# Splitting the probabilities in SBUF and turning them by DMA for tiles 0, 1 and 11 too, and a new order at both ends of attention

### What does this kernel compute?

```python
def attention(x, kv_c, Wq, w_kc_q, w_kc_kv, W_qr, W_kr, Wo):      # x is layernormed
    q_big = einsum(q_hk, w_kc_q)
    scores = einsum(q_big @ W_qr, kv_rope @ W_kr)
    attn = softmax(scores, axis=-1)
    ctx_c = einsum('bhsl,bld->bhsd', attn, kv_rope)
    return einsum('bhsd,hkd->bshk', ctx_c, w_kc_kv).reshape(b, s, H * K) @ Wo.T
def bit_linear(x, w, b):
    scale_x = 127 / clip(max(abs(x), -1), 1e-5)
    x_dq = clip(round(x * scale_x), -128, 127) / scale_x
    gamma_w = clip(mean(abs(w)), 1e-5)
    w_dq = clip(round(w / gamma_w), -1, 1) * gamma_w
    return x_dq @ w_dq.T + b
x = x + tanh(g_xattn) * attention(layernorm(x), ...)
y = layernorm(x)
x = x + tanh(g_ffn) * bit_linear(silu(bit_linear(y, gate_w, gate_b)) * bit_linear(y, val_w, val_b), out_w, out_b)
```

### Which lines change?

Tiles 0, 1 and 11 join TURNED. In steps 0 and 1 TensorE computes both halves of the scores ahead of the values product that stood between them; ScalarE exponentiates before it copies the high parts of the last values, and the sums of step 1 move behind the exponentials and the normalised tile 3. The transposes of tile 0 are issued in step 1. At the other end the work on the feed-forward biases moves from steps 14 and 15 to steps 11 and 12, and the clips and roundings of the last weights move behind the softmax; the first feed-forward tile waits for each ternary weight piece by itself. The biases are no longer divided by the weight scale: GpSimd multiplies the rows that they meet by its inverse, with one more small operation per tile. Buffers for Wo's transposes are reassigned.

```diff
--- before.py
+++ after.py
@@ -55,7 +55,8 @@
 NU = 8
 GATE, VAL, OUT = range(NM)
 MATS = (GATE, OUT, VAL)
-TURNED = (2, 3, 12, 13)
+TURNED = (0, 1, 2, 3, 11, 12, 13)
+RECYCLED = {10: 2, 11: 2, 12: 8, 13: 8, 14: 10, 15: 10}
 
 
 def build(nc, x, ctx_kv, g_x, g_f, Wq, Wcq, Wckv, Wqr, Wkr, Wo, gw, gb, vw, vb, ow, ob, cos_t, sin_t, out):
@@ -96,7 +97,7 @@
         wo_sb = XA[:, :, :].rearrange("p t n -> p (t n)").rearrange("p (m n) -> p m n", m=DM)
         T_sb = raf[:, 0:4096].rearrange("p (h n) -> p h n", h=H)
         W_sb = raf[:, 4096:8192].rearrange("p (h n) -> p h n", h=H)
-        woT = [raf[:, i:i + 512] for i in 2 * (8192, 8704, 0, 512, 1024, 1536) + (0, 512, 8192, 8704)]
+        woT = [raf[:, i:i + 512] for i in (8192, 8704, *range(0, 4096, 512), 8192, 8704, 2048, 2560, 3072, 3584)]
 
         prob = raf[:, 0:2048].rearrange("p (s n) -> p s n", s=2)
         probT = raf[:, 2048:4096].bitcast(F16).rearrange("p (s t j n) -> p s t j n", s=2, t=2, j=NJ)
@@ -125,7 +126,7 @@
         xqr = raf[:, 4096:4736].bitcast(BF16).rearrange("p (s n) -> p s n", s=2)
         xq = xqr[:, :, 0:D]
         xqT = raf[:, 4736:5376].bitcast(BF16).rearrange("p (s m n) -> p s m n", s=2, m=DM + 1)
-        rcol = xqr[:, :, D:D + P].rearrange("p s (g k) -> p s g k", g=4)
+        rcol = xqr[:, :, D:D + P].rearrange("p s (m g k) -> p s m g k", m=2, g=2)
         xm = xn
         absolute = xn.bitcast(BF16)
 
@@ -159,8 +160,7 @@
         spare_act = sb("spare_act", [P, 1], F32)
         below1 = sb("below1", [P, 1], F32)
         below2 = sb("below2", [P, 1], F32)
-        unit = sb("unit", [P, 1], F32)
-        rest = sb("rest", [P, 2, 2], F32)
+        rest = sb("rest", [P, 3, 2], F32)
         hm = sb("hm", [P, 2, 3], F32)
         ah = sb("ah", [P, 2, 8], F32)
 
@@ -221,7 +221,7 @@
         f_hs, f_hr, f_hq, f_o, f_res, f_x2, f_x3 = (sem(n) for n in ("f_hs", "f_hr", "f_hq", "f_o", "f_res", "f_x2", "f_x3"))
         l_hT = [[sem(f"l_hT{s}{q}") for q in range(2)] for s in range(2)]
         f_hl, f_xb, f_tob, f_r, f_r0 = sem("f_hl"), sem("f_xb"), sem("f_tob"), sem("f_r"), sem("f_r0")
-        s_low, s_unit, s_b0, s_b16, s_brow = sem("s_low"), sem("s_unit"), sem("s_b0"), sem("s_b16"), sem("s_brow")
+        s_low, s_b0, s_b16, s_brow = sem("s_low"), sem("s_b0"), sem("s_b16"), sem("s_brow")
 
         x_t = x.rearrange("b (t p) d -> b p t d", p=P)
         out_t = out.rearrange("b (t p) d -> (b t) p d", p=P)
@@ -334,6 +334,13 @@
                 for k in range(2):
                     sp.dma_start_transpose(out=probT[:, t % 2, k], in_=prob_parts(t)[:, k, :]).then_inc(l_p[t % 2], 16)
 
+            def turn_xq(t, s):
+                sp.wait_ge(f_xq, t + 1)
+                if old(t, 2):
+                    sp.wait_ge(f_v, NC * t - NC)
+                sp.wait_ge(f_r, 6 * t + 6)
+                sp.dma_start_transpose(out=xqT[:, s, :, :], in_=xqr[:, s, :]).then_inc(l_xT[s], 16)
+
             load_sums(0)
             for t in range(NT):
                 if 3 <= t + 1 < NT:
@@ -347,11 +354,15 @@
                         load_unit(unit_p, MATS[t // TB - 1], i, t % 2, t % TB // 2, l_up)
                         if t > TB:
                             turn_terns(t - 1, i)
+                        if t == NT - 1 and i == 0:
+                            turn_xq(0, 0)
+                if t == 1:
+                    turn_parts(0)
                 if t + 1 < NM * TB:
                     load_sums(t + 1)
-                if t - 1 in TURNED:
+                if t > 1 and t - 1 in TURNED:
                     turn_parts(t - 1)
-                if t == NM * TB - 1:
+                if t == NM * TB - 2:
                     sp.wait_ge(a_pv, NT // 2)
                     for g in range(4):
                         half = (gb, vb)[g // 2].rearrange("(a q f n) -> f a q n", a=1, q=2, f=2)[g % 2]
@@ -375,14 +386,6 @@
                     sp.wait_ge(f_x3, t - NT + 4)
                 sp.dma_start(out_t[t], XA[:, t, :]).then_inc(l_out[k], 16)
 
-            def turn_xq(t, s):
-                sp.wait_ge(f_xq, t + 1)
-                if old(t, 2):
-                    sp.wait_ge(f_v, NC * t - NC)
-                sp.wait_ge(f_r, 5 * t + 5)
-                sp.dma_start_transpose(out=xqT[:, s, :, :], in_=xqr[:, s, :]).then_inc(l_xT[s], 16)
-
-            turn_xq(0, 0)
             for i in range(2):
                 sp.wait_ge(u_tern, 2 * (NT - TB) - 1 + i)
                 turn_terns(NT - 1, i)
@@ -424,12 +427,13 @@
                     pool.tensor_scalar(nm[:, s, :], mv[:, s, 0:1], rs[:, s, :], -1.0, ALU.mult, ALU.mult).then_inc(a_nm, 1)
 
             def attend(t, s):
-                if t < NT - 2:
+                if t < NT - 2 and t != 1:
                     rstd(t + 2, s)
+                if t == 0:
+                    rstd(3, 1)
                 if t == NT - 2:
                     pool.wait_ge(a_xn, NT)
                     rstd2(0, 0)
-                    rstd2(1, 1)
                 pool.wait_ge(a_rec, t + 1)
                 p = prob[:, s, :].rearrange("p (h l) -> p h l", h=H)
                 pool.tensor_tensor(p, p, rsum[:, s, :].unsqueeze(2).to_broadcast((P, H, L)), ALU.mult).then_inc(a_prob, 1)
@@ -444,14 +448,14 @@
                 pool.wait_ge(f_am, 3 * t + 3)
                 if old(t, 2):
                     pool.wait_ge(l_xT[s], 16 * i)
+                pool.tensor_tensor(rest[:, 0, :], gam[:, 2, 0:2], am[:, s, 2:3].to_broadcast((P, 2)), ALU.mult).then_inc(f_r, 1)
                 for k in range(3):
-                    left = am[:, s, 2:3] if k == 0 else rest[:, s, k - 1:k]
-                    pool.tensor_tensor(rcol[:, s, :, k:9:3], left.unsqueeze(2).to_broadcast((P, 4, 3)),
-                                       ones[:, 0:12].rearrange("p (g n) -> p g n", g=4), ALU.mult).then_inc(f_r, 1)
+                    pool.wait_ge(f_r, 6 * t + 2 * k + 1)
+                    pool.tensor_tensor(rcol[:, s, :, :, k:9:3], rest[:, k, :].unsqueeze(2).unsqueeze(3).to_broadcast((P, 2, 2, 3)),
+                                       ones[:, 0:12].rearrange("p (m g n) -> p m g n", m=2, g=2), ALU.mult).then_inc(f_r, 1)
                     if k < 2:
-                        pool.wait_ge(f_r, 5 * t + 2 * k + 1)
-                        pool.tensor_tensor(rest[:, s, k:k + 1], left, rcol[:, s, 0, k:k + 1], ALU.subtract).then_inc(f_r, 1)
-                        pool.wait_ge(f_r, 5 * t + 2 * k + 2)
+                        pool.wait_ge(f_r, 6 * t + 2 * k + 2)
+                        pool.tensor_tensor(rest[:, k + 1, :], rest[:, k, :], rcol[:, s, :, 0, k], ALU.subtract).then_inc(f_r, 1)
 
             rstd(0, 0)
             rstd(1, 1)
@@ -462,6 +466,7 @@
                     pool.wait_ge(f_r0, 1)
                 attend(t, t % 2)
                 if t == NT - 2:
+                    rstd2(1, 1)
                     inverse_rows(0, 0, 0)
 
             def add_outcome(t):
@@ -529,8 +534,8 @@
             def wo_copy(h):
 
                 act.wait_ge(woT_done, h + 1)
-                if h >= 6:
-                    act.wait_ge(v_done, (h - 6) // 2 * 2 + (4 if h in (12, 13) else 2))
+                if h in RECYCLED:
+                    act.wait_ge(v_done, RECYCLED[h])
                 act.activation(woT[h], B45[h % 2][:, :], ACT.Copy).then_inc(woT_copied, 1)
 
 
@@ -638,9 +643,8 @@
 
                 if n == 0:
                     act.wait_ge(l_b, 64)
-                    act.wait_ge(s_unit, 3)
-                    act.activation(bias, bias, ACT.Copy, scale=unit[:, :]).then_inc(s_b0, 1)
-                act.wait_ge(s_b0, n + 1)
+                else:
+                    act.wait_ge(s_b0, 1)
                 act.activation(bias16, bias, ACT.Copy).then_inc(s_b16, 1)
 
             def sums(t, s):
@@ -652,42 +656,46 @@
 
                 if t == 1:
                     x_high(2, 0)
-                if t == 1:
-                    v_high_part(NJ - 1, 1)
-                if t and t < NM * TB:
+                if 1 < t < NM * TB:
                     sums(t, s)
                 if t:
                     prob_high(t - 1, 1 - s)
+                if t == 1:
+                    unit_sum(0, GATE, 1, 1)
+                if t == NT - 1:
+                    x_integers(0, 0, 0)
+                act.wait_ge(a_sub, t + 1)
+                act.activation(prob[:, s, :], prob[:, s, :], ACT.Exp, scale=scl[:, 2:3]).then_inc(a_exp, 1)
                 if t == NT - 1:
                     tern(t - 1, 1)
-                act.wait_ge(a_sub, t + 1)
-                act.activation(prob[:, s, :], prob[:, s, :], ACT.Exp, scale=scl[:, 2:3]).then_inc(a_exp, 1)
                 if t == 0:
-                    v_high_part(NJ - 1, 0)
+                    v_high_part(NJ - 2, 1)
+                if t == 1:
+                    v_high_part(NJ - 1, 1)
                 if t < NT - 2:
                     normal(t + 2, s)
                     if t:
                         x_part(t + 2)
                 if t == 0:
-                    sums(0, 0)
-                if t == NT - 2:
```

(70 more changed lines are left out.)

### What did one profiled run look like?

How to read it: one execution, slowest core, us unless ns; L and a number is a source line. 1 busy time by engine, 2 the same in 40 slices (tenths; PEclk the granted TensorE clock), 3 DMA queues, 4 the chain that set the end, 5 groups by cost and what they waited for, 6 DMA issues and landing times.

```text
span 480.7 us, 7115 instructions
## 1 busy us (share of the span) xinstructions
PE 463.6 (96%) x2344; PEld 229.8 (48%) x2358; DVE 394.8 (82%) x730; ACT 299.4 (62%) x429; POOL 123.4 (26%) x183
## 2 busy tenths in 40 slices
PE   7998999999799999999999998999999999999996
PEld 7776784433344444544554443344444444444442
DVE  2388687656868999999999998999998989888783
ACT  3665997655754888888866766544555544555440
POOL 0000000002222222222333231234544444443510
PEclk9999999999999999999999999999999999999999
DMA  9997000047566999999969854142443344433424
GB/s 264 336 391 301 1 0 1 0 164 278 184 207 174 230 268 226 288 241 240 259 155 210 184 149 76 37 80 57 96 100 79 81 94 91 93 82 80 101 68 109
DMA packets 120381, 73.00 MB, mean 152 GB/s; under 512 B 96160, under 2 KB 102816, under 8 KB 119840
## 3 DMA queue, kind: packets, MB, share of 16 engines
q1 hardware_dynamic: 119520, 72.31, 57.8%
q10 hardware_dynamic: 832, 0.33, 0.3%
HBM read 45.61 MB, written 4.19 MB: 104 GB/s over the span
## 4 chain that ended last, share of the span: by engine, by line
PE 57%; DVE 26%; ACT 10%; issue 4%; DMA 2%; POOL 1%; ACTq 0%; DVEq 0%; POOLq 0%
PE B L986 21%; PE B L1011 10%; DVE RA L1176 7%; PE B L870 5%; PE B L839 4%; ACT RA L603 3%; PE B L897 3%; PE B L925 3%; DVE ssum L1258 3%; DVE RA L1168 3%; PE B L978 2%; ACT RA L610 2%; DVE smax L1230 1%; PE B L781 1%; PE B L762 1%
## 5 line engine op out<-in xcount | busy, mean ns | idle before, releaser
L986 PE MATMUL B<-GA,RA 128*128 128x512 bf16 x512 | 116.2, 380 | 0.0
L925 PE MATMUL B<-VA,RA 128*128 128x512 f16 x384 | 85.5, 379 | 2.4 <-DVE RA L1168 2.4
L897 PE MATMUL B<-GA,RA 128*128 128x512 f16 x384 | 86.2, 379 | 1.1 <-DVE RA L1251 1.1
L986 PEld LDWEIGHTS B<-GA,RA 128*128 128x128 bf16 x512 | 47.5, 98 | 59.9 <-issue 7.3
L711 ACT ACTIVATE GA<-B,unscale 128x512 f32<-128x512 f32 x64 | 43.1, 685 | 34.3 <-PE B L986 30.6
L897 PEld LDWEIGHTS B<-GA,RA 128*128 128x128 f16 x384 | 37.1, 98 | 48.2 <-issue 5.0
L925 PEld LDWEIGHTS B<-VA,RA 128*128 128x128 f16 x384 | 37.4, 98 | 45.9 <-issue 3.4
L1011 PE MATMUL B<-VA 128*128 128x512 bf16 x242 | 56.8, 379 | 1.8 <-DMA VA<-VA 1.0
L1323 DVE SCALAR_TENSOR_TENSOR VA<-B,unscale,GA 128x512 f32<-128x512 f32 x64 | 47.0, 746 | 13.2 <-PE B L986 10.8
L435 POOL TENSOR_TENSOR RA<-RA,rsum 128x1024 f32<-128x1024 f32 x16 | 36.2, 2262 | 82.6 <-DVE rsum L1262 82.6
L1011 PEld LDWEIGHTS B<-VA 128*128 128x128 bf16 x256 | 25.0, 98 | 31.5 <-DVE XA L1371 1.5
(11 more groups left out here) (138 smaller groups left out, 689.1 us busy)
## 6 DMA issues: line engine op xcount, KB each, us to landing
RA<-L_ffn_gate_w SPq DMA_DIRECT2D x16, 512.0 KB, 4.6
RA<-L_ffn_out_w SPq DMA_DIRECT2D x16, 512.0 KB, 4.7
RA<-L_ffn_val_w SPq DMA_DIRECT2D x16, 512.0 KB, 4.8
VA<-L_xattn_Wq SPq DMA_DIRECT2D x4, 1024.0 KB, 12.7
XA<-L_xattn_Wo SPq DMA_DIRECT2D x4, 1024.0 KB, 13.6
XA<-x SPq DMA_DIRECT2D x4, 1024.0 KB, 9.6
out<-XA SPq DMA_DIRECT2D x16, 256.0 KB, 2.2
VA<-L_xattn_w_kc_q SPq DMA_DIRECT2D x4, 384.0 KB, 5.0
```

Of the source, the lines that this page charges most:

```text
L897: mm = pe.matmul(B01[:, half, :], xnT[:, s, xp, m, :], GA[:, gp, m, b, 512 * half:512 * half + 512], start=(n == 0), stop=(n == 3 * DM - 1))
L925: mm = pe.matmul(B45[s][:, :], probT[:, s, pp, j, :], VA[:, b, vp, j, :], start=(j == 0 and n == 0), stop=(j == NJ - 1 and n == 2))
L986: mm = pe.matmul(bank, xqT[:, s, m, :], w[:, c // 2, 2 * (c % 2):2 * (c % 2) + 2, :, m, :], start=(first and m == 0), stop=(not first and ...
```

### How fast was the old version?

| | us |
|---|---|
| time, median of 3 runs | 482.33 (481.79 to 482.45) |
| the profiled execution: its own time | 482.51 |
| span of its trace | 480.7 |
| PE busy | 463.6 (96%) |
| DVE busy | 394.8 (82%) |
| ACT busy | 299.4 (62%) |
| POOL busy | 123.4 (26%) |

### What happened to the run time?

New time over old: 1.0076, so slower.

The kernel became slower: 485.07 us (median of ten runs, 483.85 to 488.29) against 481.97 us before on the same chip, a ratio of 1.0076 (95% interval 1.0055 to 1.0096). The forecast was 477.1 us.

What follows compares the result with a forecast made beforehand. TensorE was taken to set the pace through attention. Gains of 3.2 + 2.5 + 2.0 = 7.7 us, less a 2.5 us charge, left 5.2 us: 482.3 - 5.2 = 477.1 us, range 474.0 to 480.6 us.

Steps and rivals of the forecast that it cites:

- charge for new waits inside attention: In attention: 2.5 us charged for the wait for tile 1's turned parts and bias work in VectorE's fullest steps.
- Removed turns and idle time at the start: Start of attention: TensorE loses turns of 1.07 and 1.10 us and 2.5 us idle time, 4.7 us gained.
- The late parts of tile 1: Near attention's start: loads and sums delay tile 1's turned parts, so its mix waits 2 to 4 us.
- Tile 11: In attention: taking tile 11's turn of eight transposes off TensorE saves about as much as tile 0's or 1's.
- The end of attention: Last mixes, which waited 0.81 and 1.62 us for VectorE's low parts, start about 2 us sooner.
- the sum: Whole kernel: removed turns 3.2, idle time at the start 2.5 and earlier last mixes 2.0, 7.7 us in all.
- GpSimd's extra operation: One more small GpSimd operation per tile: said to be off the path, with no time charged.
- The strongest counter-case: Tile 1's parts: wait exceeds 7.7 us, delay enters SyncE's order, about 484 us; slower by over 0.2%: chance 0.05.

### Why was the prediction wrong?

The main cause of the slower kernel is one small load, that of the feed-forward's output bias. SyncE issues it behind the transposes of the last ternary weights, the change rounds those weights later, and VectorE waited 4.88 us for the load at the start of the feed-forward. The prediction failed where it took for granted that a lead at the end of attention reaches the end of the kernel; its charge for new waits inside attention was also too small, 2.5 us where 5.5 us were lost.

**Removed turns and idle time at the start: right in size, with luck in it.** The prediction counted 4.7 us for the turns of tiles 0 and 1 and the idle time around them. The first mix of attention began 4.51 us sooner (128.39 against 132.90 us). But 0.54 us of that was there when the first scores began (105.03 against 105.57 us), which was in no term. And TensorE's idle time up to that mix fell by 1.2 us instead of 2.5 us (1.66 against 2.83 us), as it now waited 1.66 us for VectorE ahead of the scores of tile 2.

**The late parts of tile 1: the right mechanism.** It expected the sums of weights, each waiting for its load, to delay the turned parts of tile 1, and the mix of tile 1 to wait 2 to 4 us. ScalarE waited 2.82 and 1.17 us for such loads. TensorE waited 1.21 us for the transposed x of tile 3 and then 1.80 us for tile 1's parts, just under the range. After them the lead was 1.17 us.

**The charge for this and the bias work: too small.** The prediction set 2.5 us against both together. The start alone took back 3.3 us (4.51 less 1.17). Without the turn of tile 11 the lead had risen to 2.03 us (241.86 against 243.89 us). The steps in which the feed-forward biases are now split took back 2.2 us, all that was left: at the scores of the last tile the lead was -0.15 us. VectorE sets the pace there. Its step took 11.70 us with one bias operation of 1.27 us and 10.51 us without, where TensorE needs 10.36 us. In a kernel with the load of the output bias issued ahead of the last weight transposes and the bias work moved back to the end of attention, the waits vanished and the time was 478.79 us, against 480.40 us with the early load alone.

**Tile 11: the 1.1 us did not come.** A turn keeps TensorE's stream for 0.87 us (243.02 to 243.89 us), as the next matmuls begin before its last one ends. With the early load, the kernel took 480.40 us with tile 11 split in SBUF and 480.33 us with it turned by TensorE, and over the steps concerned the two traces differ by 0.06 us. While VectorE set the pace, less work on TensorE was more waiting. With the bias work back at the end, TensorE no longer waited there, and the saving stayed: the scores of the last tile began 2.3 us ahead of the kernel before.

**The end of attention: right, 2.7 us for the 2.0 forecast.** The last mix began at 289.29 instead of 291.88 us, as the clips and biases no longer stand ahead of VectorE's low parts; the lead went from -0.15 to 2.6 us. At that point 5.2 us were forecast.

**What decided the sign was not in the sum.** The prediction stopped at the end of attention and took for granted that a lead there reaches the end. It even credited the later clips as a gain, and did not ask what waits for the weights that they clip. SyncE issues DMAs in order; the load of the output bias stood behind the transpose of the last rounded weights. That transpose moved to 294.8 us, the load to 296.07 (293.62 before), and it landed near 300.3 us, about 2.5 us later than before. VectorE, 2.5 us earlier than before, had reached the scaling of that bias at 295.4 us, idled for 4.88 us, and TensorE waited 2.70, 1.02 and 1.89 us in the first feed-forward tiles, where the kernel before has one wait of 0.94 us. With this one load issued ahead of the last weight transposes, and nothing else changed, the kernel took 480.40 us instead of 485.07 us, 4.7 us less. In the other direction, the kernel before with only this load issued at 297 us took 485.01 us instead of 482.14 us, the median of before beside it.

The Trainium skill, "DMA: Bandwidth & Descriptors", in its anatomy of one DMA, says that the DMA engines never wait on a semaphore: any such wait is made by the issuing sequencer ahead of dispatch. The trace agrees: SyncE's queue waited 6.0 and 1.5 us for ScalarE's last two roundings, and the load behind them was issued only 1.27 us after the last transpose. For a DMA issued by GpSimd the page puts the fixed cost at about 2 us, mostly completion; this load, issued by SyncE, took 4.2 us to land, and 3.0 us when issued at 287 us, and these measured times are the ones that count here.

GpSimd's extra operation was said to be off the path. No run takes it out alone; with it in place and the load early, the kernel was 1.7 us faster than the one before. No run changes the order at the start alone either, so what the new waits there cost in the end is read from one trace only.

**The strongest counter-case had the number by luck, not the cause.** It named about 484 us if the wait for tile 1's parts grew past 7.7 us; that wait was 1.80 us. The three waits behind the late load came to 5.6 us, and 0.94 us of that is in the kernel before too.

### What carries over to other kernels?

When work moves later in the program, follow all that waits for it, the issuing queue above all: an in-order queue makes every DMA behind a delayed one late, also one that needs nothing of it. Issue a small load as soon as its destination is free, ahead of waits that have nothing to do with it; here one load issued 9 us sooner was worth 4.7 us. Before moving work into earlier steps, compare the length of each engine's step there: VectorE had 10.5 us of work in a step where TensorE had 10.4 us, so two more operations of 1.27 us showed as 2.2 us of waiting in TensorE, and took the saving of the turn removed there with them. The busy share alone does not tell this: from 240 to 275 us VectorE was busy 34.1 us in the kernel before and 34.3 us in the kernel after.

### What did the hardware show that was not expected?

In the profiled execution of the kernel after, TensorE's clock fell to half for a few microseconds once its three waits at the start of the feed-forward were over. The view by stretches, with the granted clock in the third column from the end:

```profile
312.00:314.60 2.60, 0.71 (x7) 0.13 (x4) 2.60 (x6) 2.25 (x4) 0.00 (x0) 1.00 0.51 96
314.60:316.00 1.40, 1.40 (x9) 0.60 (x6) 1.30 (x5) 0.00 (x0) 0.07 (x1) 0.75 1.00 192
316.00:318.00 2.00, 2.00 (x6) 0.68 (x5) 1.97 (x4) 1.48 (x3) 1.61 (x7) 0.50 0.02 3
318.00:319.60 1.60, 1.60 (x7) 0.60 (x6) 1.57 (x3) 0.41 (x1) 0.83 (x1) 0.77 0.45 91
```

A clock of 0.50 is the lower of the two levels, 1.2 GHz. Sixteen matmuls took 5.31 us there and 3.63 us in the other half tiles, 1.68 us more. Ahead of it TensorE had idled 2.70, 1.02 and 1.89 us within 15 us. The Trainium skill, "TensorE: Matmul & The Clock Gate", describes the throttled state as the default, which activity releases; the trace agrees as far as it goes, with the lower level right behind the least busy stretch. It comes and goes from run to run: the ten executions had mean clocks from 0.989 to 1.0 and times from 488.29 (0.993) to 483.85 us (1.0). Even the one at full clock is 1.9 us slower than the median of before, so the fall of the clock adds to the loss and does not explain all of it. The kernel before with the late load shows the same: at a granted clock of 1.0 its profiled execution took 484.99 us, against 482.51 us for the kernel before, also at 1.0. What sets it off in one run and not in the next stays open: that same execution had waits of 1.04 and 1.89 us, though not the first of 2.70 us, and kept the full clock.
